# A mixture-of-experts block: the last additions behind the tile pipeline, four neighbouring tokens to a partition

## The chip, the cores and the metric

One core of one Trainium2 chip runs the whole kernel as one program. The metric is the device time of an execution in microseconds. TensorE, VectorE, ScalarE, GpSimd and SyncE each take their own list of instructions in order, and wait for one another by semaphores. In the profile they are PE (its weight loads PEld), DVE, ACT, POOL and SP; a "q" behind a name (SPq, ACTq) is the engine's sequencer, which issues DMA transfers and waits.

## What is computed

The input x has 4 batches of 512 tokens with 128 features. Each batch is normalised, attends with 16 heads of 8 features to its own 77 context rows, and the result is added to x. Then a layer of 8 experts follows, of which each token uses two:

```
x = x + xattn(layernorm(x), ctx_768, ...)
x_flat = layernorm(x)                               # 2048 tokens
logits = x_flat @ gate_w.T ; top_v, top_i = top_k(logits, 2) ; probs = softmax(top_v)
for each expert e:
    hidden = silu(x_flat @ wg[e].T) * (x_flat @ wu[e].T)        # 512 wide
    acc += probability_of_e[:, None] * (hidden @ wd[e].T)
x = x + acc
```

Only the two chosen experts of a token have a probability above zero, so the kernel computes just those.

## The kernel before

**Stages.** A plan written out by hand (the text PLAN) gives the order of steps that all engines follow. Steps of attention and routing come first; the tiles of the expert layer, steps L:0 to L:17 in the plan, begin between them, and the rest of the tiles runs in the function pipeline (line 321): tiles up to 33 in a loop unrolled by four, then steps 34 to 40 written out one by one.

**Where a token stands.** A batch of 512 tokens lies in on-chip memory as 128 partitions by LT = 4 slots. In x, in the returned rows yr and in out, the pattern "(t p) d -> p t d" puts token 128·t + p into partition p, slot t. So a partition's four rows lie 64 KB apart in x and out, and every row is a run of its own: 512 B for x and out, 1 KB in yr, where the two results of one token stand side by side. ret_row (line 475) holds, for each token and choice, the row of yr to which its result goes.

**The expert layer.** Each (token, choice) is scattered by GpSimd with an indirect DMA into a table xg ordered by expert (line 506). The table is cut into TILES = 39 tiles of 128 rows; LAST is 38. As every expert's last tile may be part empty, some rows are padding, and a padding row's result is thrown away. SyncE loads one tile after another (line 373). In step c of the pipeline TensorE forms the gate and up products of tile c (lines 600 to 602, into st), transposes the input of tile c+1 (line 605, into PSUM bank work[0]), transposes hid of tile c-1 (line 610, into opv), and forms the down product of tile c-2 (line 622, into bank work[1]). Before the down product it waits until VectorE has read the one before out of work[1] (line 620, semaphore s_y). ScalarE takes the silu (line 766) and copies (lines 770 and 778); VectorE subtracts to get the low part of the input (line 912), multiplies silu by up (hid, line 917), and scales the down product by the token's probability (ysb, line 924). GpSimd scatters ysb into yr by an indirect DMA (line 516).

Several buffers share memory, and a name in the profile can be the older one: osb is hid, qt the silu, xnT the transposed hid, qs_odd the split input, xs the returned rows yb, xb the output x2 of batches 1 and 3 (and the input tiles), x_even the x2 of batches 0 and 2.

**The end.** When SyncE has loaded the last tile it waits until the first AHEAD = 31 tiles have been returned, which covers every row of batches 0 to 2, and loads these rows of yr, 512 KB per batch (line 409). In steps 38, 39 and 40 of the pipeline VectorE first adds the two returned rows to x2 of batch 0, 1 and 2 (add_returned, lines 900 to 904, two additions per batch), then does the step's own work. SyncE waits for each batch's additions (semaphore s_fin) and stores the batch. Then it waits for all tiles' returns, loads the rows of the last batch in two halves (HALVES, line 283), and stores each half as VectorE has added it. It ends when five stores have landed.

**The start.** SyncE's first transfer is x of batch 0 (line 337); VectorE takes its statistics (lines 881 to 886), GpSimd the power -0.5 (line 450), VectorE the normalised rows (line 892), and TensorE transposes them.

Of the kernel before, what the change touches and what calls it, by code (L numbers as in the profile page):

```python
# [5 lines left out]
ALU = mybir.AluOpType  # L6
# [7 lines left out]
P = 128  # L14
B, L, D = 4, 512, 128
LT = L // P
NT = B * LT
# [4 lines left out]
E, I, TOPK = 8, 512, 2  # L22
# [12 lines left out]
LAST = TILES - 1  # L35
# [74 lines left out]
def xattn_moe(nc, x, ctxT, wq, bq, stack, wk, wv, wo, bo, gateT, wgu, wd, low, out):  # L110
    xg = nc.dram_tensor("xg", (E * SPAN + DUMMY * P, ROWW), F32, kind="Internal").ap()
    yr = nc.dram_tensor("yr", (RET + P, D), F32, kind="Internal").ap()

    with ExitStack() as ctx:
# [7 lines left out]
        xb = sb("xb", [P, B, LT, D])  # L122
# [157 lines left out]

        PAIRS = H // 2
        last = B - 1
        HALVES = (slice(0, LT // 2), slice(LT // 2, LT))

        steps = [(kind,) + tuple(int(n) for n in at.split(",")) for kind, at in (word.split(":") for word in PLAN.split())]

# [34 lines left out]
        def pipeline(eng, step):  # L321
            with eng.Fori(0, (STOP - FIRST) // UNROLL) as i:
                for c in range(UNROLL):
                    step(UNROLL * i + FIRST + c, FIRST + c)
            for t in range(STOP, LAST + 3):
                step(t, t)

        def at_least(eng, s, value):
            if not isinstance(value, int) or value > 0:
                eng.wait_ge(s, value)  # L330
# [3 lines left out]
        @block.sync  # L334
        def _(sp):
            def load_x(b):
                sp.dma_start(xb[:, b], x[b].rearrange("(t p) d -> p t d", p=P)).then_inc(s_x[b], 16)

            def load_wgu(e):
                sp.dma_start(wgu_s[:, e % STAGED, :], wgu[e]).then_inc(s_wgu[e], 16)  # L340


            load_x(0)
            for dst, src in ((ctxT_s[0:C], ctxT[0:C]), (wk_s[0:C], wk[0:C])):
                sp.dma_start(dst, src).then_inc(s_wk, 16)
            for b in range(1, B):
                load_x(b)
            for e in range(STAGED):
                load_wgu(e)
            for b in range(B):  # L350
                sp.wait_ge(s_nm, b + 1)
                for n in range(2):
                    sp.dma_start(qs[b % 2][ROW_MAX + n:P:32, :, :].bitcast(F32),
                                 nmT[H * n:H * n + H, b % 2, :].bitcast(F32)).then_inc(s_nmd[b % 2], 16)
                if b == 0:
                    for e in range(E):
                        sp.dma_start(wd_s[:, e, :], wd[e]).then_inc(s_wd, 16)
                    sp.wait_ge(s_pad, 1)
                    sp.dma_start(xg[E * SPAN:E * SPAN + P * DUMMY, :].rearrange("(n p) w -> p n w", p=P),
                                 padrow[:, None, :].to_broadcast([P, DUMMY, ROWW])).then_inc(s_padw, 16)  # L360
                if b == 1:
                    for e in range(STAGED, E):
                        sp.wait_ge(s_wlo[e - STAGED], 1)
                        load_wgu(e)

            blocks = xg.rearrange("(n p) w -> n p w", p=P)

            def load(t, c):
                blk = sp.value_load(tile_block[0:1, bass.ds(t, 1)], min_val=0, max_val=E * SPAN // P + DUMMY - 1)

                at_least(sp, s_t, t - 1)
                at_least(sp, s_meta, t - 1)
                sp.dma_start(xt[:, c % 2, :],
                             blocks[bass.ds(blk, 1)].rearrange("a p w -> (a p) w")).then_inc(s_ld[c % 2], 16)

            def pads(first, count):
                sp.wait_ge(s_end, 1)
                for e in range(first, first + count):
                    at = sp.value_load(pad_at[0:1, e:e + 1], min_val=e * SPAN, max_val=e * SPAN + B * L)  # L379
                    sp.dma_start(xg[bass.ds(at, P), :], padrow[:]).then_inc(s_padw, 16)  # L380

            for t in range(FIRST):
                if t == PHASE_AT[0]:
                    sp.wait_ge(s_tab, 1)
                    sp.wait_ge(s_x2, 1)
                    for b in range(PHASE_BATCHES[0]):
                        sp.wait_ge(s_disp[b], 16 * LT * TOPK)
                elif t == PHASE_AT[1]:
                    sp.wait_ge(s_tab, 2)
                    sp.wait_ge(s_disp[2], 16 * LT * TOPK)  # L390
                elif PHASE_AT[2] - 4 <= t < PHASE_AT[2]:
                    pads(2 * (t - PHASE_AT[2] + 4), 2)
                elif t == PHASE_AT[2]:
                    sp.wait_ge(s_tab, 3)
                    sp.wait_ge(s_disp[3], 16 * LT * TOPK)
                    sp.wait_ge(s_padw, 16 * (E + 1))
                load(t, t)
            with sp.Fori(FIRST // 2, (TILES - 1) // 2) as i:
                for c in range(2):
                    load(2 * i + c, FIRST + c)  # L400
            load(LAST, LAST)

            def returned(tiles):
                for n in range(YR):
                    sp.wait_ge(s_ret[n], 16 * ((tiles + YR - 1 - n) // YR))

            def load_y(b, part=slice(0, LT)):
                to = slice(LT * b + part.start, LT * b + part.stop)
                sp.dma_start(yb[:, to].rearrange("p t k d -> p t (k d)"),
                             yr[TOPK * L * b:TOPK * L * (b + 1), :].rearrange("(t p k) d -> p t (k d)", p=P, k=TOPK)[:, part]).then_inc(s_yb[b + part.start // 2], 16)  # L410

            def store(b, part=slice(0, LT)):
                sp.dma_start(out[b].rearrange("(t p) d -> p t d", p=P)[:, part], x2[b][:, part]).then_inc(s_out, 16)

            returned(AHEAD)
            for b in range(B - 1):
                load_y(b)
            for b in range(B - 1):
                sp.wait_ge(s_fin, 2 * b + 2)
                store(b)  # L420
            returned(TILES)
            for part in HALVES:
                load_y(B - 1, part)
            for n, part in enumerate(HALVES):
                sp.wait_ge(s_fin, 2 * (B - 1) + 2 * n + 2)
                store(B - 1, part)
            sp.wait_ge(s_out, 16 * (B + 1))

        @block.gpsimd
        def _(pool):  # L430
# [27 lines left out]
            def constants():  # L458
                pool.wait_ge(s_pool, 5)
                for first in (ROW_HI, ROW_LO, ROW_KLO):  # L460
# [11 lines left out]
                          allow_small_or_imprecise_dtypes=True).then_inc(s_cst, 1)  # L472
                pool.iota(head[:], [[SPAN, E]], base=0, channel_multiplier=0,
                          allow_small_or_imprecise_dtypes=True).then_inc(s_cst, 1)
                pool.iota(ret_row[:], [[TOPK * P, NT], [1, TOPK]], base=0, channel_multiplier=TOPK,
                          allow_small_or_imprecise_dtypes=True).then_inc(s_cst, 1)
                pool.iota(base[:], [[SPAN, E]], base=0, channel_multiplier=0,
                          allow_small_or_imprecise_dtypes=True).then_inc(s_cst, 1)
# [41 lines left out]
            for s in steps:  # L520
                kind = s[0]
                b = s[1]
# [44 lines left out]
        def _(pe):  # L567
# [9 lines left out]
            def step(t, c):  # L577
# [34 lines left out]
                if c >= 2:  # L612
                    if isinstance(t, int) and STOP <= c < STOP + 2:
                        down_e = pe.value_load(tile_expert[0:1, t - 2:t - 1], min_val=0, max_val=E - 1)
                    elif not isinstance(t, int) and c < FIRST + 2:
                        down_e = bass.RuntimeValue.of_register_unchecked(down_expert[c % 2], min_val=0, max_val=E - 1)
                    else:
                        down_e = expert[c - 2]
                    pe.wait_ge(s_hT, t - 1)
                    at_least(pe, s_y, t - 2)  # L620
                    for n in range(IC):
                        last = nc.tensor.matmul(work[1][:, 0:D], hT[:, c % 2, P * n:P * n + P],  # L622
                                                wd_s[:, bass.ds(down_e, 1), D * n:D * n + D].rearrange("p a n -> p (a n)"),
                                                start=(n == 0), stop=(n == IC - 1))
                    last.then_inc(s_d, 1)
# [122 lines left out]
        def _(act):  # L748
# [114 lines left out]
                    nc.scalar.activation(gexp[:], gap[:], ACT.Exp).then_inc(s_gexp, 1)  # L863

            pipeline(act, step)

        @block.vector
        def _(dve):
# [35 lines left out]
                    dve.wait_ge(s_fin, 2 * n + k + 1)  # L904

            def step(t, c):
                if c >= LAST:
                    add_returned(c - LAST, slice(0, LT), c - LAST)
                if c + 1 <= LAST:
                    dve.wait_ge(s_eT, t + 2)  # L910
                    at_least(dve, s_up, t)
# [6 lines left out]
                if c >= 2:  # L918
                    dve.wait_ge(s_d, t - 1)
                    slot = (c - 2) % YR  # L920
                    at_least(dve, s_ret[slot], 16 // YR * (t - 2 - slot))
                    dve.wait_ge(s_meta, t - 1)
                    V.tensor_copy(ridx[:, slot:slot + 1], meta[:, bass.ds(t - 2, 1), 1])
                    V.tensor_scalar(ysb[:, slot, :], work[1][:, 0:D], meta[:, bass.ds(t - 2, 1), 0], None, ALU.mult).then_inc(s_y, 1)  # L924
                if c + 1 <= LAST:
                    dve.wait_ge(s_ld[(c + 1) % 2], 8 * (t + 1 - (c + 1) % 2) + 16)
                    V.tensor_copy(meta[:, bass.ds(t + 1, 1), :].rearrange("p a w -> p (a w)"), xt[:, (c + 1) % 2, D:D + 2]).then_inc(s_meta, 1)
# [173 lines left out]
                        V.tensor_copy(pad_at[:], head[0:1, :]).then_inc(s_end, 1)  # L1101

            pipeline(dve, step)
            for n, part in enumerate(HALVES):
                add_returned(B - 1, part, B - 1 + n)

# [53 lines left out]
```

## Time and profile before

| | |
|---|---|
| median of 3 runs | 240.25 us (238.91 to 240.73) |
| the profiled execution | 241.17 us, of which the span from the first to the last instruction is 239.4 us |
| TensorE matmul busy | 209.2 us, 87% of the span |
| TensorE weight load busy | 159.2 us, 66% |
| VectorE busy | 154.9 us, 65% |
| ScalarE busy | 128.3 us, 54% |
| GpSimd busy | 127.0 us, 53% |
| mean granted TensorE clock | 0.94 of full |
| DMA | 19,868 packets, 19.41 MB, mean 81 GB/s |

The profile shows one execution. "Busy" is the time in which an instruction of the engine ran; a line of a timeline gives the start, the duration, the engine, the line of the kernel, the operation with its output and inputs, how many in a row ("x4"), and in brackets how long the engine stood idle before and what ended that.

### The profile page before, as it was taken

The page shows a single profiled execution, that of the slowest core. Times are in us where ns is not written, and L with a number is a line of the kernel's source. Part 1 is how long each engine was busy: PE and PEld are TensorE (multiplying, and loading weights), DVE is VectorE, ACT ScalarE, POOL GpSimd, SP SyncE. Part 2 cuts the span into 40 slices and gives each one's busy share as a digit, 9 for nine tenths or more (in the row PEclk, how much of TensorE's full clock was granted, in tenths as well). Part 3 has the DMA queues.
Part 4 walks back from the last instruction along what each step waited for, and adds up shares of the span by engine and source line. Part 5 has one row for each costly group of instructions (what it writes and reads, how often), then busy time and mean ns, then how long its engine had stood idle before and what let it go on. Part 6 is the DMA issues. An engine that isn't in the chain of part 4 may idle for free.

```text
span 239.4 us, 5269 instructions
## 1 busy us (share of the span) xinstructions
PE 209.2 (87%) x1283; PEld 159.2 (66%) x1284; DVE 154.9 (65%) x584; ACT 128.3 (54%) x224; POOL 127.0 (53%) x155
## 2 busy tenths in 40 slices
PE   7297989999999989719999997999999999999810
PEld 7254666457656534317898886788888888888710
DVE  5859678378788778775987497444545454444832
ACT  2155179978876978824544444445544445555300
POOL 7998029667508837945747367743333333333340
PEclk9769599999999999976999999999999999999985
DMA  5920008524121111011212134321111111113734
GB/s 153 365 103 1 1 3 247 194 82 156 48 89 37 33 36 45 33 35 38 67 57 53 51 80 112 88 69 45 47 44 49 50 44 43 34 30 118 243 88 131
DMA packets 19868, 19.41 MB, mean 81 GB/s; under 512 B 2898, under 2 KB 16535, under 8 KB 19846
## 3 DMA queue, kind: packets, MB, share of 16 engines
q1 hardware_dynamic: 16736, 14.66, 20.5%
q0 software_dynamic: 2272, 4.24, 5.4%
q10 hardware_dynamic: 838, 0.25, 0.5%
q8 instruction: 10, 0.16, 0.3%
q14 instruction: 12, 0.10, 0.1%
HBM read 12.60 MB, written 6.73 MB: 81 GB/s over the span
## 4 chain that ended last, share of the span: by engine, by line
PE 59%; DVE 12%; DMA 8%; issue 6%; POOL 6%; SPq 5%; ACT 2%; POOLq 0%; DVEq 0%; ACTq 0%
PE work L622 11%; PE st L600 7%; PE st L601 6%; PE st L602 6%; PE opv L610 5%; PE st L688 4%; PE work L673 4%; DMA xs<-yr 3%; PE opv L698 3%; POOL xg L506 3%; DMA xb<-xg 2%; PE work L658 2%; PE work L605 2%; DVE xs L892 2%; SPq L379 1%
## 5 line engine op out<-in xcount | busy, mean ns | idle before, releaser
L516 POOL DMA_INDIRECT yr<-ysb,ridx x39 | 39.2, 1006 | 58.9 <-DVE ysb L924 54.6
L766 ACT ACTIVATE qt<-st 128x512 f32<-128x512 f32 x39 | 23.4, 599 | 41.7 <-PE st L602 41.6
L506 POOL DMA_INDIRECT xg<-xs,row x32 | 32.0, 999 | 24.9 <-DVE xs L1085 12.9
L622 PE MATMUL work<-wd_s,xnT 128*128 x312 | 41.4, 276 | 0.8 <-DVE ysb L924 0.8
L622 PEld LDWEIGHTS work<-wd_s,xnT 128*128 128x128 f32 x312 | 37.9, 192 | 1.0 <-issue 0.9
L912 DVE TENSOR_TENSOR qs_odd<-work,qs_odd 128x128 fp32r<-128x128 f32 x39 | 11.3, 290 | 39.9 <-ACT qs_odd L770 39.8
L600 PE MATMUL st<-split,qs_odd 128*128 x78 | 34.8, 446 | 2.4 <-DVE qs_odd L912 2.3
L844 ACT ACTIVATE ex<-st 77x1024 f32<-77x1024 f32 x32 | 31.9, 1018 | 5.7 <-PE st L688 4.5
L601 PE MATMUL st<-split,qs_odd 128*128 x78 | 31.3, 401 | 0.0
L602 PE MATMUL st<-split,qs_odd 128*128 x78 | 31.3, 401 | 0.0
L1018 DVE TENSOR_REDUCE nmx<-work 128x4 f32<-128x308 f32 x64 | 27.8, 473 | 5.1 <-PE work L673 4.0
L778 ACT COPY xnT<-opv 128x512 f32<-128x512 f32 x39 | 22.9, 586 | 8.2 <-PE opv L610 8.2
L917 DVE TENSOR_TENSOR osb<-st,qt 128x512 f32<-128x512 f32 x39 | 26.6, 681 | 0.0
L610 PE MATMUL opv<-ident,osb 128*128 128x128 f32 x156 | 23.4, 273 | 0.4 <-DVE osb L917 0.4
L610 PEld LDWEIGHTS opv<-ident,osb 128*128 128x128 f32 x156 | 18.2, 140 | 3.8 <-DVE osb L917 0.6
L600 PEld LDWEIGHTS st<-split,qs_odd 128*128 128x128 f32 x78 | 15.0, 192 | 5.3 <-issue 3.2
L698 PE MATMUL opv<-ex,vp 77*32 77x512 f32 x128 | 16.6, 603 | 0.7 <-ACT ex L844 0.7
L602 PEld LDWEIGHTS st<-split,qs_odd 128*128 128x128 f32 x78 | 14.9, 191 | 3.3
L770 ACT CAST qs_odd<-work 128x128 fp32r<-128x128 f32 x39 | 10.4, 266 | 11.6 <-PE work L605 11.6
L601 PEld LDWEIGHTS st<-split,qs_odd 128*128 128x128 f32 x78 | 15.1, 193 | 1.8
L605 PE MATMUL work<-ident,xb 128*128 128x128 f32 x39 | 11.1, 284 | 4.4 <-DMA xb<-xg 4.4
L552 POOL TENSOR_TENSOR split<-wgu_s,split 128x1024 fp32r<-128x1024 f32 x6 | 14.2, 2384 | 0.0
(180 smaller groups left out, 360.1 us busy)
## 6 DMA issues: line engine op xcount, KB each, us to landing
wgu_s<-wgu_dram SPq DMA_DIRECT2D x8, 512.0 KB, 6.6
xb<-xg SPq DMA_DIRECT2D x39, 65.0 KB, 1.9
wd_s<-wd_dram SPq DMA_DIRECT2D x8, 256.0 KB, 3.8
xs<-yr SPq DMA_DIRECT2D x3, 512.0 KB, 6.3
xb<-x_dram SPq DMA_DIRECT2D x4, 256.0 KB, 5.8
yr<-ysb,ridx POOLq DMA_INDIRECT x39, 2.3
xg<-padrow SPq DMA_DIRECT2D x8, 65.0 KB
xg<-xs,row POOLq DMA_INDIRECT x32, 2.4
```

The lines of the kernel that those rows point to most:

```text
L506: pool.indirect_dma_start(out=xg, out_offset=bass.IndirectOffsetOnAxis(ap=row[:, t, k:k + 1], axis=0), in_=xs[:, t, k, :], in_offset=None) ...
L516: pool.indirect_dma_start(out=yr, out_offset=bass.IndirectOffsetOnAxis(ap=ridx[:, slot:slot + 1], axis=0), in_=ysb[:, slot, :], in_offset= ...
L600: nc.tensor.matmul(st[:, 2 * n + c % 2, :], ehi[:, c % 2, :], whi_e, start=True, stop=False)
L601: nc.tensor.matmul(st[:, 2 * n + c % 2, :], ehi[:, c % 2, :], wlo_e, start=False, stop=False)
L602: nc.tensor.matmul(st[:, 2 * n + c % 2, :], elo[:, c % 2, :], whi_e, start=False, stop=True).then_inc(done, 1)
L610: last = nc.tensor.transpose(opv[:, P * n:P * n + P], hid[:, (c + 1) % 2, P * n:P * n + P], ident[:])
L622: last = nc.tensor.matmul(work[1][:, 0:D], hT[:, c % 2, P * n:P * n + P], wd_s[:, bass.ds(down_e, 1), D * n:D * n + D].rearrange("p a n -> ...
L698: last = nc.tensor.matmul(opv[32 * g:32 * g + 32, :], vp[:, b, i // 2, i % 2, g, :], ex[:, (2 * n + g // 2) % ER, g % 2, :], start=(i % 2 ...
L766: nc.scalar.activation(sg[:, c % 2, :], st[:, c % 2, :], ACT.Silu).then_inc(s_silu, 1)
L844: nc.scalar.activation(ex[:, n % ER], st[0:M, 2 * (n % 2):2 * (n % 2) + 2, :], ACT.Exp, scale=SCALE).then_inc(s_e, 1)
L917: V.tensor_tensor(hid[:, c % 2, :], st[:, 2 + c % 2, :], sg[:, c % 2, :], ALU.mult).then_inc(s_hid, 1)
L1018: V.tensor_reduce(nmx[:, b % 2, lt, :, i], w[:, 0:G * M].rearrange("p (g m) -> p g m", g=G), X, ALU.max, negate=True).then_inc(s_mx, 1)
```

## The change

Four things change.

- The row order: x is loaded, yr read and out written by "(p t) d -> p t d". Partition p now holds tokens 4p to 4p + 3 of its batch, which are one run in memory. ret_row is counted by the new order.
- The additions of batches 0 to 2 leave steps 38 to 40 of VectorE's pipeline and come behind it, ahead of the last batch's.
- Their stores leave SyncE's queue; ScalarE issues them behind its own pipeline, each when its additions are done. The last batch is loaded, added and stored whole (HALVES has one part), by SyncE; the end waits for four stores.
- In step 39 the down product (of tile 37) goes to bank work[0], which has no other use by then, and the wait ahead of the down products of steps 39 and 40 asks for one tile less.

```
-        HALVES = (slice(0, LT // 2), slice(LT // 2, LT))
+        HALVES = (slice(0, LT),)
...
+        def down_bank(c):
+            return work[0] if c == LAST + 1 else work[1]
+
+        def store(eng, n, b, part=slice(0, LT)):
+            eng.wait_ge(s_fin, 2 * n + 2)
+            eng.dma_start(out[b].rearrange("(p t) d -> p t d", p=P)[:, part], x2[b][:, part]).then_inc(s_out, 16)
...  SyncE
-                sp.dma_start(xb[:, b], x[b].rearrange("(t p) d -> p t d", p=P)).then_inc(s_x[b], 16)
+                sp.dma_start(xb[:, b], x[b].rearrange("(p t) d -> p t d", p=P)).then_inc(s_x[b], 16)
...
-                             yr[TOPK * L * b:TOPK * L * (b + 1), :].rearrange("(t p k) d -> p t (k d)", p=P, k=TOPK)[:, part]).then_inc(s_yb[b + part.start // 2], 16)
-
-            def store(b, part=slice(0, LT)):
-                sp.dma_start(out[b].rearrange("(t p) d -> p t d", p=P)[:, part], x2[b][:, part]).then_inc(s_out, 16)
+                             yr[TOPK * L * b:TOPK * L * (b + 1), :].rearrange("(p t k) d -> p t (k d)", p=P, k=TOPK)[:, part]).then_inc(s_yb[b + part.start // 2], 16)
...
             for b in range(B - 1):
                 load_y(b)
-            for b in range(B - 1):
-                sp.wait_ge(s_fin, 2 * b + 2)
-                store(b)
             returned(TILES)
             for part in HALVES:
                 load_y(B - 1, part)
             for n, part in enumerate(HALVES):
-                sp.wait_ge(s_fin, 2 * (B - 1) + 2 * n + 2)
-                store(B - 1, part)
-            sp.wait_ge(s_out, 16 * (B + 1))
+                store(sp, B - 1 + n, B - 1, part)
+            sp.wait_ge(s_out, 16 * B)
...  GpSimd
-                pool.iota(ret_row[:], [[TOPK * P, NT], [1, TOPK]], base=0, channel_multiplier=TOPK,
+                pool.iota(ret_row[:].rearrange("p (b t) k -> p b t k", b=B), [[TOPK * L, B], [TOPK, LT], [1, TOPK]], base=0, channel_multiplier=TOPK * LT,
...  TensorE, step
-                    at_least(pe, s_y, t - 2)
+                    at_least(pe, s_y, t - 3 if c > LAST else t - 2)
...
-                        last = nc.tensor.matmul(work[1][:, 0:D], hT[:, c % 2, P * n:P * n + P],
+                        last = nc.tensor.matmul(down_bank(c)[:, 0:D], hT[:, c % 2, P * n:P * n + P],
...  ScalarE
             pipeline(act, step)
+            for b in range(B - 1):
+                store(act, b, b)
...  VectorE, step
-                if c >= LAST:
-                    add_returned(c - LAST, slice(0, LT), c - LAST)
...
-                    V.tensor_scalar(ysb[:, slot, :], work[1][:, 0:D], meta[:, bass.ds(t - 2, 1), 0], None, ALU.mult).then_inc(s_y, 1)
+                    V.tensor_scalar(ysb[:, slot, :], down_bank(c)[:, 0:D], meta[:, bass.ds(t - 2, 1), 0], None, ALU.mult).then_inc(s_y, 1)
...
             pipeline(dve, step)
+            for b in range(B - 1):
+                add_returned(b, slice(0, LT), b)
             for n, part in enumerate(HALVES):
                 add_returned(B - 1, part, B - 1 + n)
```

## Rows read from the trace of the kernel before

**Rows 1.** The page: the span, and the chain that ended last, by engine.

```profile
span 239.4 us, 5269 instructions
...
PE 59%; DVE 12%; DMA 8%; issue 6%; POOL 6%; SPq 5%; ACT 2%; POOLq 0%; DVEq 0%; ACTq 0%
```

**Rows 2.** The timeline from 223 us: start, duration, engine, line, operation.

```profile
223.14 0.60 ACT L766 ACTIVATE qt<-st 128x512 f32<-128x512 f32 x1 [1.01 <-PE st L602]
...
223.60 1.24 POOL L516 DMA_INDIRECT yr<-ysb,ridx  x1 [1.86 <-DVE ysb L924]
...
224.75 0.69 DVE L917 TENSOR_TENSOR osb<-st,qt 128x512 f32<-128x512 f32 x1
...
225.42 0.34 DVE L924 TENSOR_SCALAR ysb<-work,meta 128x128 f32<-128x128 f32 x1
225.50 0.42 PEld L610 LDWEIGHTS opv<-ident,osb 128*128 128x128 f32 x4 [0.57 <-DVE osb L917]
225.50 0.66 PE L610 MATMUL opv<-ident,osb 128*128 128x128 f32 x4 [0.38 <-DVE osb L917]
...
226.86 1.08 POOL L516 DMA_INDIRECT yr<-ysb,ridx  x1 [2.01 <-issue]
...
227.32 0.34 DVE L924 TENSOR_SCALAR ysb<-work,meta 128x128 f32<-128x128 f32 x1
227.58 1.41 DVE L903 TENSOR_TENSOR x_even<-x_even,xs 128x512 f32<-128x512 f32 x2
227.90 0.97 PEld L622 LDWEIGHTS work<-wd_s,xnT 128*128 128x128 f32 x8 [0.94 <-issue]
227.91 1.15 PE L622 MATMUL work<-wd_s,xnT 128*128 x8 [0.75 <-DVE ysb L924]
228.42 1.42 POOL L516 DMA_INDIRECT yr<-ysb,ridx  x1 [0.49 <-issue]
...
229.23 0.34 DVE L924 TENSOR_SCALAR ysb<-work,meta 128x128 f32<-128x128 f32 x1
230.33 0.98 POOL L516 DMA_INDIRECT yr<-ysb,ridx  x1 [0.49 <-issue]
...
235.37 1.80 DVE L903 TENSOR_TENSOR xb<-xb,xs 128x256 f32<-128x256 f32 x4 [5.80 <-DMA xs<-yr]
```

**Rows 3.** The chain that ended last, from 200 us: start, duration, what.

```profile
230.33 2.15 DMA yr<-ysb,ridx
...
232.60 2.74 DMA xs<-yr
```

**Rows 4.** The timeline of the first 8 us.

```profile
3.82 0.87 DVE L881 BATCH_NORM_STATS2 stat<-xb 128x6 f32<-128x128 f32 x4 [0.99 <-DMA xb<-x_dram]
...
5.40 1.04 POOL L450 TENSOR_TENSOR rstd<-ve,negpow 128x4 f32<-128x4 f32 x1 [0.89 <-DVE ve L886]
```

**Rows 5.** The page, section 2: DMA packets of the whole span.

```profile
DMA packets 19868, 19.41 MB, mean 81 GB/s; under 512 B 2898, under 2 KB 16535, under 8 KB 19846
```

**Rows 6.** Line 337, the four loads of x, 256 KB each in 512 B runs.

```profile
DMA to landing us min/median/max: 3.0/5.8/6.4
```

**Rows 7.** Line 357, the eight loads of wd, 256 KB each in 2 KB runs.

```profile
DMA to landing us min/median/max: 2.6/3.8/5.3
```

**Rows 8.** The timeline of GpSimd, 150 to 160 us: scatters back to back.

```profile
154.06 1.00 POOL L516 DMA_INDIRECT yr<-ysb,ridx  x1 [0.30 <-issue]
```

**Rows 9.** Line 340, the eight loads of wgu, 512 KB each in 4 KB runs.

```profile
DMA to landing us min/median/max: 3.3/6.6/9.0
```

**Rows 10.** DMA issues: output and input, engine, count, KB each, median us to landing.

```profile
out_dram<-x_even SPq DMA_DIRECT2D x2, 256.0 KB, 2.3
xs<-yr SPq DMA_DIRECT2D x2, 256.0 KB, 2.9
...
out_dram<-xb SPq DMA_DIRECT2D x2, 128.0 KB, 1.8
```

**Rows 11.** Stretches of 0.5 us: busy of each engine, PEclk, DMA share, GB/s.

```profile
234.50:235.00 0.50, 0.00 (x0) 0.00 (x0) 0.00 (x0) 0.00 (x0) 0.00 (x0) 0.50 1.10 387
```

## The prediction

> **What bounds the kernel now.** I read the page first: its span, and the chain that ended last. In that chain TensorE's work holds 59% and DMA 8% [rows 1]; but the middle of the kernel, where TensorE earns this share, is left almost as it was by the diff. Therefore I read the two ends of the span closely: the last 16 us, where the additions, the last returns and the stores lie, and the first 6 us, where the first block of x arrives. The change can act nowhere else.
>
> The end, in order of time. Tile 38 is the last. In step 38 VectorE first does both additions of batch 0 (one of three such pairs, the others stand at 225.68 and 227.58, 1.4 us each) and only then the product hid of tile 38, at 224.75, although ScalarE's silu, which it needs, had ended at 223.74 [rows 2]. TensorE's transposes waited 0.38 us for it, and the last down-projection another 0.75 us for ysb of tile 37, because both tiles share one PSUM bank [rows 2]. Then comes GpSimd: the scatter of tile 38 starts 0.76 us after its ysb ended (229.23 + 0.34 = 229.57, start 230.33) and lands after 2.15 us; SyncE loads the last batch's rows at 232.60, and the first half lands after 2.74 us [rows 2, 3]. Four half additions take 1.80 us, the stores follow, and the span ends at 239.4 [rows 1, 2]. So in the last 9 us it is a chain of latencies in which no engine is busy for long.
>
> The start: VectorE waited for x of batch 0 until 3.82 us, and GpSimd's first power waited 0.89 us for VectorE [rows 4].
>
> **The change part by part, against the span of 239.4 us.** This execution took 241.17 us, 1.8 us around its span, and was 0.9 us above the median of 240.25; I carry the difference over to the median.
>
> *Row order of x, returned rows and output.* A partition now holds four neighbouring tokens, so a load of x or a store moves 2 KB in one run per partition where there were four of 512 B, and a load of returned rows 4 KB where there were four of 1 KB. Each of the three kinds falls from 2,048 pieces to 512, together 4,608 of the 19,868 packets [rows 5]. Only the first load of x stands on the chain. It landed in 3.0 us; the nearest row with 256 KB in runs of 2 KB is wd, at best 2.6 us [rows 6, 7]. I take 0.4 us off. The bounds are 0 (the time is latency) and 0.89 us, where GpSimd's own earlier work takes over [rows 4]. The later x loads and the three early loads of returned rows lie beside other work. The iota for return rows gets one more dimension among GpSimd's constants; a few hundredths of a microsecond, hidden or not.
>
> *Additions of batches 0 to 2 behind the pipeline; second bank.* VectorE can form hid of tile 38 at about 223.85. TensorE's 0.38 us before the transposes goes, and with the second bank the 0.75 us before the last down-projection: 1.13 us. By the idle time of its weight loads at the same two places it is 0.57 + 0.94 = 1.51 us [rows 2]. I take the middle, 1.3, so ysb of tile 38 ends near 228.25 in place of 229.57. What is late next is GpSimd. The scatter of tile 36 starts at 225.76 + 0.76 = 226.5, and that of tile 37 at about 227.95. Back to back, GpSimd leaves 0.30 us between scatters [rows 8]; a scatter undisturbed is 0.98 us, so tile 38's would end at 227.95 + 0.98 + 0.30 + 0.98 = 230.2, or 1.1 us before today's 231.31.
>
> But the six additions, 4.26 us from 228.25 to 232.5, now lie exactly over these two scatters. The trace has the collision: the three scatters near additions took 1.24, 1.08 and 1.42 us, and the undisturbed last one 0.98 [rows 2]. With 0.26 to 0.44 us more on each of the two, the scatter ends 0.4 us earlier than now, which I take. The Trainium skill speaks against this part too: SBUF — State Buffer, section Who interferes with whom, says that a VectorE instruction with two SBUF inputs contends with a GpSimd instruction that reads SBUF, and one of them waits fully. By it this gain would shrink to nothing or turn into a loss, which is the slow rival below.
>
> *The last batch in one piece.* Today its first half lands 2.74 us after the issue, and additions end at 237.17, 4.57 us after it [rows 2, 3]. In one piece the nearest row is a 512 KB load in runs of 4 KB, 3.3 us at best [rows 9]; two whole additions at 0.71 us make it 3.3 + 0.03 + 1.42 = 4.75 us, 0.2 later. The final store carries 256 KB instead of 128 KB: with 512 B runs 2.3 us against 1.8 [rows 10]. Runs of 2 KB should give some of the 0.5 back, as on the loads; I take 0.25. Together 0.45 us lost, between 0 and 0.8 (half a microsecond for the store, 0.3 for a load that is as late as the second half is now, by the median of 2.9 us [rows 10]).
>
> *Stores on ScalarE's queue.* ScalarE has nothing behind them, and SyncE loses three waits that stood before the wait for all returns, so no engine loses time. But the stores follow their additions, which end at 224.7, 227.1 and 229.0 now [rows 2] and at some 229.7, 231.1 and 232.5 afterwards. The third is issued when the last load is, at about 232.2 to 232.5, and the DMA engines are already full in that load today: share 1.10 at 387 GB/s [rows 11]. 262 KB at that rate is 0.68 us; the bounds are 0 and 0.7, and I take 0.4, since the overlap will be partial. The Trainium skill (DMA: Bandwidth & Descriptors, Issuing engines are not separate DMA queues) has the same: another issuing engine saves issue time alone.
>
> *Nothing else:* one wait for a store less at the end, and the same number of VectorE instructions in the pipeline but for the moved six.
>
> The sum: -0.4 (start) -0.4 (scatter) +0.45 (one piece) +0.4 (collision) = +0.05 us: nothing. I forecast **240.2 us**.
>
> **Rivals.**
>
> *The gains add up and the losses stay away.* x lands 0.89 us earlier, the scatters are not stretched (1.1 us), the third store has passed before the load's bytes flow, and the load and the store in long runs cost 0.1 us: -1.9 us, 238.4 us. For it: the quickest load of wgu with 4 KB runs [rows 9] is not later than the second half today. Against it: the stretched scatters. Chance 0.2, and in less than half of these does it reach 1%.
>
> *Additions hold up GpSimd for their whole run.* Place: the scatter of tile 38, under six back-to-back additions on VectorE with hardly a gap between them. If GpSimd gets its turn only behind the last one, the scatter starts at 232.5 instead of 230.33, 2.2 us late; with the one-piece load (+0.45) and no collision left (the stores are then ahead), less 0.4 at the start, +2.25 us, or 242.5 us; without the gain at the start it is +2.6. It decides from the point at which each of the two scatters is stretched by over 0.55 us, for then the 1.1 us is gone. This is what the rule of the SBUF page, in the Trainium skill, would do at its worst. Against it: a scatter over a pair of additions was stretched by 0.44 us, less than one addition. Chance 0.1, for about half of which the loss passes 1%.
>
> *The pieces do not change the transfers,* that is, the 0.4 us of the start does not come because fixed latency makes the 3.0 us. Then the sum is +0.45: 240.7 us. Chance 0.2.
>
> The forecast itself has the remaining 0.5; its own range is 239.3 to 241.1.
>
> **How the numbers follow.** All bounds together reach from -2.3 (0.9 + 1.1 + 0.3 for a last store and load quicker than taken) to about +2.6 us. A measurement of this kernel tells about 1%, 2.4 us, from no change, and its three runs lie 1.8 us apart; so only the ends of the two outer rivals count. Faster by over 1%: 0.09, from the first. Slower by over 1%: 0.06, from the second with the unknown. Within: 0.85. The range for 8 in 10 is 238.4 to 241.8: it takes in most of the first rival, the third, and the second where the stretch stays under 1 us.
>
> **What the profile after would show.** Packets near 15,260. VectorE's first wait for x ending near 3.4 and GpSimd's first power near 5.0. The hid of the last tile right behind its silu, no idle time of TensorE before the last transposes and the last down-projection. Scatters of tiles 37 and 38 of 1.2 to 1.4 us with 0.3 us between them; a last load of some 3.3 to 3.8 us to landing; additions of the last batch as two of 0.7 us; the final store near 2.1 us. I am wrong if the last scatter starts later than 230.3 measured from the same tile step, if the last load needs over 4.5 us, if the first load of x does not land earlier, or if the span differs by more in the middle, between 6 and 220 us, than at its ends: for that part I reason that everything shifts together.

## The result and the profile after

The changed kernel is slower: 17 executions of it have a median of 240.69 us, 17 of the kernel before one of 238.91 us, and the ratio on record is 1.0056 (95% interval 1.0031 to 1.0080), or 0.7 to 1.9 us; the quotient of the two medians is 1.0075 and lies inside. I had forecast 240.2 us and no difference.

The two profiles seem to say the opposite: the profiled execution after has a span of 237.1 us, and that of before 239.4 [rows 1]. The executions of either kernel spread over some 3 us, and the profile of before is the longest of its kernel (241.17 us), that of after the shortest of its own (238.85 us). The rows in stretches of 6 us show where these two executions differ; the columns are the stretch's length, the busy time of TensorE, its weight loads, VectorE, ScalarE and GpSimd, then TensorE's granted clock, the DMA share and GB/s. Before:

```profile
12.00:18.00 6.00, 5.74 (x13) 3.21 (x12) 3.05 (x8) 3.32 (x8) 5.67 (x10) 0.65 0.25 98
...
24.00:30.00 6.00, 5.68 (x16) 3.64 (x16) 3.67 (x9) 1.17 (x2) 0.08 (x1) 0.51 0.01 1
```

After:

```profile
12.00:18.00 6.00, 4.99 (x13) 2.57 (x11) 3.66 (x8) 3.56 (x9) 5.86 (x9) 0.79 0.29 115
...
24.00:30.00 6.00, 5.07 (x24) 3.35 (x25) 4.62 (x11) 2.38 (x8) 0.00 (x0) 1.00 0.00 1
```

TensorE's clock was at its lower level (1.2 GHz) from 23 to 30 us in the one execution and at 2.4 GHz in the other, in a part of the kernel that the diff does not touch. So spans of two executions must not be subtracted here: up to the start of the last silu these two differ by 3.2 us (223.14 against 219.91). What can be compared is a piece that starts at the same instruction. I use two: the start, until VectorE has the first x, and the end, from the start of the last silu (tile 38, line 766) to the last instruction.

The page after, beside [rows 1] and [rows 5]:

```profile
span 237.1 us, 5264 instructions
...
DMA packets 15228, 19.41 MB, mean 82 GB/s; under 512 B 2866, under 2 KB 10359, under 8 KB 15206
...
PE 63%; DVE 11%; DMA 7%; issue 6%; POOL 6%; SPq 5%; ACT 1%; POOLq 1%; DVEq 0%; ACTq 0%
```

The packets fell by 4,640; the longer runs account for 4,608. The start, beside [rows 4]: x is there 0.22 us earlier, and GpSimd's power follows.

```profile
3.60 0.87 DVE L883 BATCH_NORM_STATS2 stat<-xb 128x6 f32<-128x128 f32 x4 [0.77 <-DMA xb<-x_dram]
...
5.18 1.04 POOL L450 TENSOR_TENSOR rstd<-ve,negpow 128x4 f32<-128x4 f32 x1 [0.68 <-DVE ve L888]
```

The end, from the timeline after, beside [rows 2]:

```profile
219.91 0.60 ACT L766 ACTIVATE qt<-st 128x512 f32<-128x512 f32 x1 [1.01 <-PE st L602]
...
222.22 2.08 PE L622 MATMUL work<-wd_s,xnT 128*128 x16
...
224.41 0.34 DVE L924 TENSOR_SCALAR ysb<-work,meta 128x128 f32<-128x128 f32 x1
224.67 1.41 DVE L905 TENSOR_TENSOR x_even<-x_even,xs 128x512 f32<-128x512 f32 x2
224.72 1.49 POOL L516 DMA_INDIRECT yr<-ysb,ridx  x1 [0.30 <-issue]
...
226.51 1.15 POOL L516 DMA_INDIRECT yr<-ysb,ridx  x1 [0.30 <-issue]
...
228.96 0.32 SPq L416 DMA_DIRECT2D xs<-yr  x1
229.01 0.34 ACTq L333 DMA_DIRECT2D out_dram<-x_even  x1
233.24 1.42 DVE L905 TENSOR_TENSOR xb<-xb,xs 128x512 f32<-128x512 f32 x2 [4.26 <-DMA xs<-yr]
234.69 0.34 SPq L333 DMA_DIRECT2D out_dram<-xb  x1
```

From the silu at 219.91 the end is 237.1 - 219.91 = 17.19 us; before, it was 239.4 - 223.14 = 16.26 us [rows 1, 2]. So the end has become 0.93 us longer. The last two down-projections now run in one go (x16, no idle time), ysb of tile 38 is written 1.6 us earlier after the silu than before (4.50 against 6.09 us), and the last load is issued 0.41 us earlier (9.05 against 9.46). Then all of it is lost: additions wait 4.28 us from the load's issue instead of 2.77. The third store, on ScalarE's queue, is issued 0.05 us behind that load. The stretches of 0.5 us show the two together:

```profile
230.00:230.50 0.50, 0.00 (x0) 0.00 (x0) 0.00 (x0) 0.00 (x0) 0.00 (x0) 0.50 1.30 82
...
231.00:231.50 0.50, 0.00 (x0) 0.00 (x0) 0.00 (x0) 0.00 (x0) 0.00 (x0) 0.50 0.95 348
231.50:232.00 0.50, 0.00 (x0) 0.00 (x0) 0.00 (x0) 0.00 (x0) 0.00 (x0) 0.50 0.98 397
232.00:232.50 0.50, 0.00 (x0) 0.00 (x0) 0.00 (x0) 0.00 (x0) 0.00 (x0) 0.50 1.02 410
232.50:233.00 0.50, 0.00 (x0) 0.00 (x0) 0.00 (x0) 0.00 (x0) 0.00 (x0) 0.50 0.67 254
```

The same load in a version without the early stores ("No early stores" below), where it is issued at 230.84:

```profile
231.50:232.00 0.50, 0.00 (x0) 0.00 (x0) 0.00 (x0) 0.00 (x0) 0.00 (x0) 0.50 0.69 98
232.00:232.50 0.50, 0.00 (x0) 0.00 (x0) 0.00 (x0) 0.00 (x0) 0.00 (x0) 0.50 0.60 205
232.50:233.00 0.50, 0.00 (x0) 0.00 (x0) 0.00 (x0) 0.00 (x0) 0.00 (x0) 0.50 0.94 369
233.00:233.50 0.50, 0.00 (x0) 0.00 (x0) 0.00 (x0) 0.00 (x0) 0.00 (x0) 0.50 0.82 336
```

Both begin with a stretch of high share and few bytes (1.30 at 82 GB/s, and 0.69 at 98 without a store), so this stretch alone is no sign of the collision. What differs is what follows: with the store the engines move 350 to 410 GB/s from 231.0 to 232.5 us and 254 to 233.0, some 700 KB, where the load alone moves some 455 KB in its last three lines. The stores' issue-to-landing times are 2.0 us at best and in the middle, and 4.4 us for the slowest of the four.

### The profile page after: what moved, and what is told of

It is laid out like the page before. It is cut to its first block, busy times and chain, and to the rows that moved or that the text cites. A ratio compares the mean times of both kernels' runs of the same rounds, so it can differ in the third digit from the quotient of the medians.

```text
span 237.1 us, 5264 instructions
## 1 busy us (share of the span) xinstructions
PE 206.4 (87%) x1283; PEld 157.2 (66%) x1284; DVE 155.0 (65%) x582; ACT 128.0 (54%) x224; POOL 126.6 (53%) x155
## 4 chain that ended last, share of the span: by engine, by line
PE 63%; DVE 11%; DMA 7%; issue 6%; POOL 6%; SPq 5%; ACT 1%; POOLq 1%; DVEq 0%; ACTq 0%
PE work L622 12%; PE st L600 7%; PE st L601 7%; PE st L602 7%; PE opv L610 6%; PE st L688 4%; PE work L673 4%; PE opv L698 3%; POOL xg L506 3%; PE work L605 2%; PE work L658 2%; DMA xs<-yr 2%; DVE xs L894 2%; DMA xb<-xg 2%; SPq L386 2%
## 5 line engine op out<-in xcount | busy, mean ns | idle before, releaser
L600 PEld LDWEIGHTS st<-split,qs_odd 128*128 128x128 f32 x78 | 15.2, 195 | 5.1 <-issue 3.1
L602 PEld LDWEIGHTS st<-split,qs_odd 128*128 128x128 f32 x78 | 15.1, 193 | 3.4
L601 PEld LDWEIGHTS st<-split,qs_odd 128*128 128x128 f32 x78 | 15.2, 195 | 1.8
```

Of the source, the lines that this page charges most:

```text
L600: nc.tensor.matmul(st[:, 2 * n + c % 2, :], ehi[:, c % 2, :], whi_e, start=True, stop=False)
L601: nc.tensor.matmul(st[:, 2 * n + c % 2, :], ehi[:, c % 2, :], wlo_e, start=False, stop=False)
L602: nc.tensor.matmul(st[:, 2 * n + c % 2, :], elo[:, c % 2, :], whi_e, start=False, stop=True).then_inc(done, 1)
```

## The experiments

Each kernel was timed beside the kernel before (three sets, medians of before 239.03, 239.02 and 239.10 us), and its profile gives the end in the three numbers of this table, in us after the start of the last silu. "Load" is the issue of the last load, "add" the first addition of the last batch, that is the landing of what it needs.

| kernel | load | add | end | ratio to before (95%) |
|---|---|---|---|---|
| before | 9.46 | 12.23 | 16.26 | |
| after | 9.05 | 13.33 | 17.19 | 1.0056 (1.0031 to 1.0080) |
| tail only | 9.07 | 13.78 | 17.89 | 1.0078 (1.0047 to 1.0108) |
| order only | 9.28 | 12.27 | 16.23 | 0.9981 (0.9944 to 1.0019) |
| before, 38 transposes | 9.32 | 12.10 | 16.15 | 1.0008 (0.9975 to 1.0041) |
| after, 38 transposes | 9.08 | 13.37 | 17.21 | 1.0061 (1.0029 to 1.0093) |
| after, no early stores | 9.04 | 12.59 | 16.50 | 0.9991 (0.9957 to 1.0025) |
| after, additions in the pipeline | 9.01 | 12.47 | 16.38 | 1.0024 (0.9986 to 1.0061) |
| after, two halves | 9.06 | 12.38 | 16.49 | 1.0029 (0.9994 to 1.0063) |
| after, halves, additions spread | 9.05 | 11.71 | 15.61 | 0.9959 (0.9925 to 0.9993) |
| after, additions from PSUM | 8.67 | 12.62 | 16.45 | 0.9984 (0.9949 to 1.0018) |
| after, no early additions | 8.37 | 11.81 | 15.72 | 0.9975 (0.9944 to 1.0005) |
| after, additions in the pipeline, halves | 9.17 | 11.75 | 15.66 | 0.9979 (0.9948 to 1.0011) |

The end repeats well: 16.26 and 16.15 for two kernels with the same end, 17.19 and 17.21 for two others.

**Tail only.** The changed kernel with the old order in its four places:

```
-  x[b].rearrange("(p t) d -> p t d", p=P)             # load_x; store likewise
+  x[b].rearrange("(t p) d -> p t d", p=P)
...
-  .rearrange("(p t k) d -> p t (k d)", p=P, k=TOPK)   # load_y; ret_row as before
+  .rearrange("(t p k) d -> p t (k d)", p=P, k=TOPK)
```

> The change with the old row order (token 128t + p in partition p); additions behind the pipeline, ScalarE's stores, second bank and the last batch in one piece stay. If the end is what makes the change slower (theory A), this is slower than before by 0.5 to 1.5 us, and its last load needs 4 us or more to land. If the start is what does it (theory B: the earlier first x moves the executions in which TensorE's clock is halved twice before 30 us), it is level with before, within 0.4 us.

Theory A: the ratio is 1.0078, 1.1 to 2.6 us, and the end is 1.6 us longer than before's. The last batch's additions wait longest of all versions:

```profile
231.08 0.36 SPq L416 DMA_DIRECT2D xs<-yr  x1
231.12 0.43 ACTq L333 DMA_DIRECT2D out_dram<-x_even  x1
235.79 1.42 DVE L905 TENSOR_TENSOR xb<-xb,xs 128x512 f32<-128x512 f32 x2 [4.71 <-DMA xs<-yr]
```

With short runs load and store take longer beside each other: 4.71 us to the addition, against 4.28 with long ones.

**Order only.** The kernel before with the new order in those four places, nothing else.

> The kernel before with the new row order alone. Theory A: level or up to 0.6 us faster than before, from a first load of x that lands 0.2 us earlier and shorter transfers at the end. Theory B: slower by about 1 us in the median, with times in two groups some 2 us apart, as the changed kernel's 17 runs (7 between 238.9 and 239.5, 10 between 240.2 and 242.2).

Theory A again: not slower; 0.2% below before, an interval that includes no change. The two ratios add up to that of the whole change, as far as intervals of 0.3 to 0.4% on either side tell: 0.78% - 0.19% = 0.59%, against 0.56%. Theory B has no support: its times do fall apart (seven at 237.0 to 238.5 us, five at 239.4 to 240.3), but their median is not above before's, and the times of the kernel before spread as far (237.7 to 240.8 us in 33 executions), so the spread does not come from the change.

**38 transposes at the start,** in both kernels:

```
-WARM = 24
+WARM = 38
```

> The kernel before with 38 instead of 24 transposes of the identity at the start, so that TensorE is busy until the first real transposes near 10.5 us. If its clock stays at full until 18 us, the stretch in which it is halved (9.4 to 16.3 us in the profile of before) costs nothing any more: theory B expects 1 to 2 us off and a spread under 1 us; theory A the same gain, but no narrower times.

> The changed kernel with 38 transposes at the start. Theory B: level with the kernel before that has the same 38, within 0.4 us, and its times no longer in two groups. Theory A: still 0.7 to 1.3 us slower than that kernel, since the end is unchanged.

Neither kernel gained. The clock of the kernel before did stay at full from 6 to 18 us, but the low stretch came later instead of going away:

```profile
12.00:18.00 6.00, 4.99 (x23) 3.20 (x21) 5.16 (x12) 4.88 (x15) 5.83 (x12) 1.00 0.29 115
18.00:24.00 6.00, 4.32 (x13) 2.49 (x11) 4.71 (x13) 1.61 (x4) 5.05 (x12) 0.73 0.00 1
24.00:30.00 6.00, 5.12 (x20) 3.70 (x21) 3.69 (x9) 1.91 (x6) 0.00 (x0) 0.70 0.01 4
```

The times did not narrow either (237.9 to 240.5 and 239.1 to 242.1 us), and the changed kernel's loss stayed. Theory B fell in all four runs. Both theories had expected the 38 transposes to take 1 to 2 us off the kernel before, and both were wrong in that.

**No early stores.** ScalarE's loop is left out, and the end waits for one store:

```
             pipeline(act, step)
-            for b in range(B - 1):
-                store(act, b, b)
...
-            sp.wait_ge(s_out, 16 * B)
+            sp.wait_ge(s_out, 16)
```

> The changed kernel without the three stores of batches 0 to 2, whose output is therefore not written; their additions stay. The last load took 4.2 us from issue to landing in the changed kernel. Theory C (the third store, issued 0.05 us after that load, and the load hold each other up): it lands in 3.3 us or less, and the kernel is 0.8 to 1.2 us faster than the changed one, level with before. Theory P (a load of 512 KB in one piece needs that long by itself): 4.0 us or more, and less than 0.4 us gained.

```profile
230.84 0.32 SPq L416 DMA_DIRECT2D xs<-yr  x1
234.39 1.42 DVE L903 TENSOR_TENSOR xb<-xb,xs 128x512 f32<-128x512 f32 x2 [3.52 <-DMA xs<-yr]
```

Between the theories: the additions begin 3.55 us after the issue instead of 4.28, and the end is 0.69 us shorter (17.19 - 16.50). So the collision costs 0.7 us; but 3.5 us is also more than 3.3, and the one piece has a price of its own.

**Additions in the pipeline.** The lines at the head of VectorE's step are put back, the loop behind the pipeline goes:

```
             def step(t, c):
+                if c >= LAST:
+                    add_returned(c - LAST, slice(0, LT), c - LAST)
...
             pipeline(dve, step)
-            for b in range(B - 1):
-                add_returned(b, slice(0, LT), b)
```

> The changed kernel with the additions of batches 0 to 2 back in steps 38 to 40 of VectorE's pipeline, so that the three stores on ScalarE's queue are over before the last load; row order, second bank and the last batch in one piece stay. Theory C: the last load lands in 3.3 us, the last scatter is as late as in the kernel before (0.4 us given back), in all 0.4 to 0.8 us faster than the changed kernel. Theory P: the load still needs 4 us or more, and the kernel is 0.3 us slower than the changed one.

```profile
225.98 1.42 POOL L516 DMA_INDIRECT yr<-ysb,ridx  x1 [0.35 <-issue]
226.58 0.34 ACTq L333 DMA_DIRECT2D out_dram<-x_even  x1
227.75 0.98 POOL L516 DMA_INDIRECT yr<-ysb,ridx  x1 [0.35 <-issue]
230.03 0.32 SPq L416 DMA_DIRECT2D xs<-yr  x1
233.49 1.42 DVE L905 TENSOR_TENSOR xb<-xb,xs 128x512 f32<-128x512 f32 x2 [6.50 <-DMA xs<-yr]
```

With the third store 3.45 us ahead of the load, the load takes what it took without stores (3.46 us to the addition), and the end is 0.81 us shorter than in the changed kernel. Against the expectation, nothing was given back: the load is issued 9.01 us after the silu, just as early as with the additions moved (9.05). Beside the second bank, moving the additions has therefore gained nothing. That the bank does it shows in the last down-projections: with the additions in the pipeline they run in one go here (first line), while the order-only kernel, without the bank, still waits for ysb (second line).

```profile
223.40 2.08 PE L622 MATMUL work<-wd_s,xnT 128*128 x16
...
223.65 1.16 PE L622 MATMUL work<-wd_s,xnT 128*128 x8 [0.75 <-DVE ysb L924]
```

**Two halves.** HALVES has two parts again, and the end waits for five stores.

> The changed kernel with the last batch in two halves again, loaded, added and stored one after the other; all else as changed. Theory P: the first half lands 2.8 to 3.0 us after the issue and the span ends about 1 us earlier than in the changed kernel. Theory C: the first half still needs 3.7 us or more, since the third store runs beside it, and at most 0.5 us is gained.

```profile
230.37 0.79 SPq L416 DMA_DIRECT2D xs<-yr  x2
230.42 0.34 ACTq L333 DMA_DIRECT2D out_dram<-x_even  x1
233.69 0.88 DVE L905 TENSOR_TENSOR xb<-xb,xs 128x256 f32<-128x256 f32 x2 [3.31 <-DMA xs<-yr]
234.60 1.40 SPq L333 DMA_DIRECT2D out_dram<-xb  x2
234.75 0.88 DVE L905 TENSOR_TENSOR xb<-xb,xs 128x256 f32<-128x256 f32 x2 [0.18 <-DMA xs<-yr]
```

Again between the two: 0.70 us is gained, but the first half lands only 3.3 us after the issue, and VectorE waits once more for the second. Both causes are at work, side by side.

**Additions spread.** Two halves, and batch 0's additions in step 38 behind ysb instead of behind the pipeline:

```
                     V.tensor_scalar(ysb[:, slot, :], down_bank(c)[:, 0:D], ...).then_inc(s_y, 1)
+                if c == LAST:
+                    add_returned(0, slice(0, LT), 0)
...
-            for b in range(B - 1):
+            for b in range(1, B - 1):
                 add_returned(b, slice(0, LT), b)
```

> The version that both theories like: the changed kernel with two halves, and batch 0's additions inside step 38 but behind ysb, so that the stores run some 1.4 us earlier and the third one is issued at least 0.8 us ahead of the last load. Both expect a last load no longer than 3.3 us for its first half and 1 to 1.5 us less than the changed kernel, which is at or up to 0.8 us below the kernel before. If a scatter is late by more than 0.5 us through the additions in step 38, less.

```profile
229.75 0.34 ACTq L333 DMA_DIRECT2D out_dram<-x_even  x1
231.14 0.79 SPq L416 DMA_DIRECT2D xs<-yr  x2
233.80 1.80 DVE L905 TENSOR_TENSOR xb<-xb,xs 128x256 f32<-128x256 f32 x4 [4.09 <-DMA xs<-yr]
```

As expected. The third store is issued 1.39 us ahead of the load, the first half lands 2.66 us after the issue, and the end is 15.61 us, 1.58 us less than in the changed kernel and 0.65 less than before. Its median of 237.83 us (ratio 0.9959, 0.9925 to 0.9993) is below both kernels, below before by an interval that only just leaves out no change.

**Additions from PSUM.** In the six early additions the second operand comes from a PSUM bank:

```
-  V.tensor_tensor(x2[b][:, part], x2[b][:, part], yb[...], ALU.add)
+  V.tensor_tensor(x2[b][:, part], x2[b][:, part], yb[...] if b == B - 1 else
+                  st[:, k, :].rearrange("p (t d) -> p t d", t=LT), ALU.add)
```

> The changed kernel in which the six early additions take their second operand from a PSUM bank instead of the returned rows (batches 0 to 2 are therefore left without their expert sums); place, size and order are the same. In the changed kernel the scatters of tiles 37 and 38 took 1.49 and 1.15 us under these additions, 0.98 undisturbed. If it is the second input from on-chip memory that holds GpSimd up (theory L), both take 0.98 to 1.05 us and the last load is issued 0.4 to 0.6 us earlier, 8.5 us after the last silu's start instead of 9.05. If any work of VectorE, or the stores behind the additions, does it (theory W), nothing changes.

```profile
224.71 1.40 DVE L905 TENSOR_TENSOR x_even<-x_even,st 128x512 f32<-128x512 f32 x2
224.76 0.98 POOL L516 DMA_INDIRECT yr<-ysb,ridx  x1 [0.30 <-issue]
226.04 0.98 POOL L516 DMA_INDIRECT yr<-ysb,ridx  x1 [0.30 <-issue]
```

Theory L. VectorE is as busy as before (1.40 us a pair), but both scatters take 0.98 us. What stretches them is the additions' second input from SBUF, the on-chip memory in which the returned rows lie. The load is issued 8.67 us after the silu, 0.38 us earlier. That is less than the 0.68 us that both scatters have become shorter: from its start to the landing the last one takes 2.45 us here and 2.14 without additions and stores. Why is not shown; the first store is issued 0.10 us behind it.

**No early additions.** They are left out together with their stores.

> The changed kernel without the six early additions and the three stores behind them (batches 0 to 2 are not written). Theories L and W both: scatters of 0.98 us, last load issued at 8.4 to 8.6 us after the last silu's start, against 9.04 in the kernel without the stores only; the span from that start to the end is 15.9 us or so, against 16.50. If the scatters stay long, neither holds.

```profile
225.59 0.98 POOL L516 DMA_INDIRECT yr<-ysb,ridx  x1 [0.30 <-issue]
226.88 0.98 POOL L516 DMA_INDIRECT yr<-ysb,ridx  x1 [0.30 <-issue]
229.15 0.32 SPq L416 DMA_DIRECT2D xs<-yr  x1
```

The load is issued at 8.37 us, 0.67 us earlier than without the stores alone, and the end is 15.72 us, as both theories said. The stretch of the two scatters is 0.51 + 0.17 = 0.68 us, which is the same.

**Additions in the pipeline, two halves.** The edits of those two experiments together.

> The changed kernel with additions back in the pipeline and two halves: of the change, row order, second bank and ScalarE's stores are left. Against the one with additions in the pipeline but one piece (16.38 us from the last silu's start to the end) it tells what the one piece costs: 0.6 to 0.8 us if its load (3.4 us) is long through its size, so 15.6 to 15.8; 16.2 or more if the halves gain nothing. Median 0.2 to 0.8 us below the kernel before.

The end is 15.66 us; in one piece it is 16.38. So the one piece costs 0.72 us where no store is in the way, or 0.88 us counted from the load's issue (7.37 against 6.49), since the load was issued 0.16 us later here (VectorE waited 0.34 us for batch 0's returned rows). The median is 0.8 us below before, the ratio 0.9979 (0.9948 to 1.0011).

## Why the prediction failed

**What held.** The place: the end decides and the start adds little. *The start:* 0.4 us was taken; VectorE had its first x at 3.82, 3.84 and 3.88 us in the three profiles with the old order, and at 3.26 to 3.73 us in the ten with the new one, 3.56 on the mean, so 0.3 us. *The scatter:* 0.4 us was taken, and the load is issued 0.41 us earlier. The stretches were taken at 0.26 to 0.44 us each and are 0.51 and 0.17. *The contention* that I had read out of three rows of before is real: the scatters took 1.49 and 1.15 us under additions with two inputs from SBUF, and 0.98 us under the same additions with one operand in PSUM. The rule of the Trainium skill (SBUF — State Buffer, Who interferes with whom), that a VectorE instruction with two SBUF inputs contends with a GpSimd instruction that reads SBUF, agrees with these numbers. The slow rival's form of it, GpSimd waiting for the whole run of additions, did not come: the longest stretch was 0.51 us, less than one addition of 0.71. So the slow rival fell, although its sign was right.

**What failed: "stores on ScalarE's queue" and "the last batch in one piece", two terms of the sum that were too small.** I had priced the end behind the load's issue at +0.85 us (0.4 and 0.45). It measured (17.19 - 9.05) - (16.26 - 9.46) = 8.14 - 6.80 = 1.34 us. The two versions with one piece and no store beside the load divide this: they need 7.46 us (no early stores) and 7.37 us (additions in the pipeline) from the load's issue to the end. So the collision, taken at 0.4, is 0.68 to 0.77 us, and the one piece, taken at 0.45, is 0.57 to 0.66 us against the halves of the kernel before.

The wrong step in the collision is "since the overlap will be partial". The store's bytes at the full rate are 0.68 us [rows 11]; I had that as the upper bound and went below it, but the last load bore all of it. The store itself took 4.4 us instead of 2.0, which cost nothing here, as nobody waited for it. In the one piece, I took for its load the quickest landing of a row of eight, 3.3 us [rows 9]; without a collision it was 3.44 to 3.55 us to the first addition. Against halves in the new row order the piece is dearer still: 0.88 us from the load's issue. The last store was right: 2.0 us to landing, where I had taken about 2.05.

With the start at 0.2 to 0.3 us where I had taken 0.4, the pieces add up to -0.22 - 0.41 + 1.34 = +0.71 us, where my sum had +0.05.

**What I missed.** I credited the earlier scatter to the moved additions and the second bank together. With the additions back in the pipeline the load is issued just as early (9.01 us), and the down-projections run in one go there too. In that version VectorE and GpSimd are level: the last scatter starts 0.76 us behind its ysb, and 0.35 us behind the scatter before it, where 0.30 us is the least seen. What the move freed on VectorE beyond that it took from GpSimd, and in exchange it brought the third store 3.2 us later than in the kernel before, onto the load. So the main part of the change gained nothing and made the collision.

The 0.38 us that TensorE waited before the transposes I had put down to the place of the additions. In before they began late, as this line shows:

```profile
223.30 1.42 DVE L903 TENSOR_TENSOR x_even<-x_even,xs 128x512 f32<-128x512 f32 x2 [0.38 <-DMA xs<-yr]
```

They waited 0.38 us for batch 0's returned rows. In the order-only kernel, which has the additions in the same place, they did not wait, and the last load was issued at 9.28 us; for the step from there to 9.01 the second bank, which takes away the wait for ysb, is the likely cause; no run has it alone. I also had the scatter of tile 36 at 226.5 us by 0.76 us behind its ysb, although [rows 2] has it at 226.86. It changed nothing in the sum.

**The number.** 240.2 us lay on a median of three executions, 240.25; with 17 it is 238.91. The forecast of no difference was made against the first, and 0.5 us off the measured 240.69 looks closer than the reasoning was. It is luck too that the third rival had 240.7 us: its reason was a first x no earlier than before, and x came earlier. I had also taken it that a measurement tells about 1% from no change; with 17 executions of each kernel the interval is 0.25% to either side.

**What stays open.** The pieces compared account for 0.93 - 0.22 = 0.7 us, the lower end of the measured 0.7 to 1.9; whether the rest is spread among executions or a third cause was not settled. Five of the 17 executions, at 241.6 to 242.2 us, have the lowest granted clock on average, 0.928; whether the change has a part in that is not shown. One of my signs of being wrong did come in the two profiles: they differ by more in the middle (3.0 us between the first x and the last silu) than at the ends. Of the 3.2 us, 2.9 are there at the first silu (109.56 us before, 106.68 after), behind the low stretches of the clock shown above; whether the clock makes all of it is not shown. It is also open why the first half of the load landed after 3.0 us in the order-only kernel and after 2.6 us in the two best. I did not try to keep TensorE's clock at full through 30 us.

## What to carry to other kernels

When work is moved behind a pipeline into a wait, price what else is in that wait: here the additions held up GpSimd, whose scatters everything waited for, and their stores met the one load on the chain. A transfer that nobody waits for must be issued so early that its bytes are gone, or so late that it starts behind the one that counts: 1.39 us ahead was enough here, 0.05 us behind was not. For two that begin together, price the one that counts with all the bytes of the other, not with a part. And when two edits serve one goal (a second bank, moved additions), try each alone: one of them may have gained it all.

## What the runs showed of the hardware that was not expected

- A 256 KB store and a 512 KB load issued 0.05 us apart on two queues hold each other up: the load lands after 4.2 us instead of 3.4 to 3.5, about the 0.68 us that the store's bytes need at 387 GB/s; the store lands after 4.4 us instead of 2.0, more than the 1.35 us that the load's bytes need at that rate.
- With fourteen more transposes TensorE was at 2.4 GHz from 6 to 18 us, yet the following 12 us had a granted clock of 0.73 and 0.70, and the kernel was no faster (1.0008, 0.9975 to 1.0041).
- The scatter of tile 36 starts about 1.1 us after its ysb has ended, in every profile looked at (3.53 and 2.43 us after the last silu's start in the changed kernel), against 0.76 us for the tiles before it; no run tells why.
